# A graph network's head reordered: weights parked unscaled, early sums parked, column degrees off the matrix engine, differences spread

**Trace summary.** One profiled execution on the slowest core, in us unless ns is written; L12 is line 12 of the kernel. 1 busy time (PEld: TensorE's weight loads), 2 busy tenths in 40 slices (PEclk: granted clock), 3 DMA queues, 4 the chain that ended last, 5 costly groups with the idle time before them and its releaser, 6 DMA issues.

```text
span 1147.3 us, 13741 instructions
## 1 busy us (share of the span) xinstructions
PE 1095.7 (96%) x5766; PEld 549.6 (48%) x5766; DVE 646.0 (56%) x982; ACT 351.3 (31%) x516; POOL 68.0 (6%) x73
## 2 busy tenths in 40 slices
PE   4799779989999999999999999999999999999997
PEld 3664334445544444554444545444454544444466
DVE  6643877997725723761561475265157526515777
ACT  2951222013323222332322333222233222222354
POOL 0110000200000002000000200000020000003100
PEclk9799999999999999999999999999999999999998
DMA  8650000000000000000000000000000000003002
GB/s 320 210 232 1 1 0 1 1 0 1 1 1 1 1 1 1 1 1 1 1 1 1 1 1 1 1 1 1 1 1 1 1 1 1 1 1 115 1 1 75
DMA packets 11005, 28.02 MB, mean 24 GB/s; under 512 B 2368, under 2 KB 6080, under 8 KB 8896
## 3 DMA queue, kind: packets, MB, share of 16 engines
q1 hardware_dynamic: 10944, 27.14, 6.4%
HBM read 25.04 MB, written 2.10 MB: 24 GB/s over the span
## 4 chain that ended last, share of the span: by engine, by line
PE 79%; DVE 16%; ACT 3%; DMA 1%; issue 1%; SPq 0%; DVEq 0%; ACTq 0%
PE psum L1326 34%; PE psum L1344 33%; PE psum L1263 4%; PE psum L1424 2%; DVE psum L942 2%; DVE psum L941 1%; PE psum L1206 1%; DVE Xu L879 1%; ACT psum L527 1%; PE psum L1596 1%; DVE Xv L879 1%; DVE Xu L884 1%; DVE Xu L890 1%; DVE Xv L890 1%; DVE Xv L884 1%; DVE Xu L887 1%
## 5 line engine op out<-in xcount | busy, mean ns | idle before, releaser
L1344 PE MATMUL psum<-work,W 128*128 128x512 f16 x2160 | 477.4, 382 | 14.1 <-DVE work L931 5.0
L1344 PEld LDWEIGHTS psum<-work,W 128*128 128x128 f16 x2160 | 212.6, 99 | 269.6 <-issue 15.1
L1326 PE MATMUL psum<-Xv,Lp 128*128 128x512 fp8e4 x896 | 197.3, 379 | 0.0
L1326 PE MATMUL psum<-Xu,Lp 128*128 128x512 fp8e4 x896 | 196.0, 379 | 0.0
L1326 PEld LDWEIGHTS psum<-Xu,Lp 128*128 128x128 f16 x896 | 87.7, 98 | 104.8
L527 ACT ACTIVATE psum<-psum,gate_b,inv 128x512 f32<-128x512 f32 x80 | 60.0, 751 | 254.1 <-DVE psum L942 254.1
L1326 PEld LDWEIGHTS psum<-Xv,Lp 128*128 128x128 f16 x896 | 87.8, 98 | 103.0
L941 DVE SCALAR_TENSOR_TENSOR psum<-work,c_gate,psum 128x512 f32<-128x512 f16 x120 | 89.8, 748 | 22.8 <-PE psum L1344 22.8
L942 DVE SCALAR_TENSOR_TENSOR psum<-work,c_gate,psum 128x512 f32<-128x512 f16 x120 | 90.7, 756 | 4.2
L914 DVE TENSOR_TENSOR work<-psum,work 128x512 f32<-128x512 f32 x16 | 11.1, 692 | 138.7 <-PE psum L1326 138.7
L924 DVE SCALAR_TENSOR_TENSOR work<-work,u_scale 128x512 f16<-128x512 f32 x48 | 36.1, 751 | 87.3 <-ACT work L504 87.3
(11 more groups left out here) (165 smaller groups left out, 841.0 us busy)
## 6 DMA issues: line engine op xcount, KB each, us to landing
work<-adj_dram SPq DMA_DIRECT2D x16, 1024.0 KB, 8.0
Xv<-x_dram SPq DMA_DIRECT2D x8, 256.0 KB, 7.8
Xv<-x_dram SPq DMA_DIRECT2D x4, 512.0 KB, 8.1
out_dram<-Xv SPq DMA_DIRECT2D x8, 256.0 KB, 2.0
Xu<-L_gnn_r_W_dram SPq DMA_DIRECT2D x1, 768.0 KB, 7.0
Xu<-L_gnn_z_W_dram SPq DMA_DIRECT2D x1, 768.0 KB, 8.4
Xu<-L_gnn_h_W_dram SPq DMA_DIRECT2D x1, 768.0 KB, 9.9
Xv<-L_gnn_o_W_dram SPq DMA_DIRECT2D x2, 256.0 KB, 3.4
```

The lines of the kernel that those rows point to most:

```text
L1326: last = mm(bank[SET_BANKS[d][b]], Lp[:, part, piece, i, :], moving(d, p, right, i), start=(fresh and i == 0 and part == HI), stop=(i == H ...
L1344: last = mm(b, W16[:, wp, q, k, m * P:(m + 1) * P], src, start=(first and i == 0 and j == 0), stop=(final and i == len(kts) - 1 and j == 2))
```

**Timings so far.**

- median of 3 runs: 1150.14 us (1149.54 to 1150.39)
- the profiled execution: 1149.19 us, its span 1147.3 us
- PE (matmul) busy: 1095.7 us, 96%
- DVE (VectorE) busy: 646.0 us, 56%
- ACT (ScalarE) busy: 351.3 us, 31%
- POOL (GpSimd) busy: 68.0 us, 6%
- chain that ended last: PE 79%, DVE 16%, ACT 3%, DMA 1%, issue 1%
- first matmul of a group of step 0: 54.35 us
- first product of step 1: 302.62 us

**Reference program.**

```python
h = jnp.maximum(_layernorm(x, axis=-1), 0.0)          # x (2048, 256) f32, adj (2048, 2048) int32 of 0 and 1
# _L0_gnn_ref(h, adj, ...), five steps:
for _ in range(5):
    s_in = state @ in_W.T + in_b
    s_out = state @ out_W.T + out_b
    a_in = Af @ s_in
    a_out = AfT @ s_out
    a = jnp.concatenate([a_in, a_out, state], axis=-1)
    r = jax.nn.sigmoid(a @ r_W.T + r_b)
    z = jax.nn.sigmoid(a @ z_W.T + z_b)
    joined = jnp.concatenate([a_in, a_out, r * state], axis=-1)
    h_hat = jnp.tanh(joined @ h_W.T + h_b)
    state = (1.0 - z) * state + z * h_hat
x = x + (jnp.tanh(state @ o1_W.T + o1_b) @ o2_W.T + o2_b)
h = jnp.maximum(_layernorm(x, axis=-1), 0.0)          # then one more layer with adj @ h[:, 0]
```

**Patch.**

- Combined weights are copied unscaled from PSUM to SBUF (`park_combined`); scaling and splitting come later, among the casts.
- x: GpSimd normalises one chunk, VectorE two, ScalarE one.
- The groups are ordered d first; groups 0 to 7 (the turned adjacency) run before the scale is known, each parked by ScalarE in SBUF (`park_sum`), and 8 to 11 also run before chunk 0. The turns of later rows and of x stand at fixed places inside the groups.
- Column degrees: VectorE adds two halves of a turned tile, ScalarE sums along the row with an accumulator, and GpSimd makes the diagonal tiles.
- The 64 differences have another order; 16 stand before chunk 0, 28 go among the rest of step 0 and 20 into step 1.

```diff
-GROUPS0 = [(p, d, q, f) for p in range(2) for d in range(2) for q in ((0, 1) if p + d == 0 else (1, 0))
+GROUPS0 = [(p, d, q, f) for d in range(2) for p in range(2) for q in ((0, 1) if d == 0 else (1, 0))
            for f in range(FT)]
-GROUP0_BANKS = [0, 1, 2, 4, 7, 0, 1, 2, 0, 1, 2, 3, 0, 1, 2, 3]
+GROUP0_BANKS = [0, 1, 0, 1, 0, 1, 0, 1, 2, 3, 0, 1, 0, 1, 2, 3]
+EARLY = 8
+SPLITS0 = [0, 1, 2, 3, 8, 9, 10, 11, 6, 7, 4, 5, 12, 13, 14, 15]
+TURN_ADJ_AT = {(0, 8): 4, (0, 22): 5, (1, 4): 6, (1, 14): 7, (1, 26): 8, (2, 8): 9, (2, 22): 10,
+               (3, 2): 11, (3, 14): 12, (3, 26): 13, (4, 8): 14, (4, 20): 15}
+TURN_X_AT = {(1, 20): 0, (2, 14): 1, (2, 28): 2, (3, 8): 3, (3, 20): 4, (4, 2): 5, (4, 14): 6, (4, 28): 7}
+SPREAD_AT = {(9, 0): (0, 1), (9, 16): (2, 3), (10, 0): (4, 5), (10, 16): (6, 7)}
+COLUMNS = [c * PER_CHUNK + k for c in ORDER for k in range(PER_CHUNK)]
...
+            def diag_column(n):
+                pool.wait_ge(cols_summed, COLUMNS.index(n) + 1)
+                nc.gpsimd.tensor_scalar(deg[:, 1, tile_cols(0, n // 2, n % 2)], ident16[:, :],
+                                        dcol2[:, n:n + 1], None, ALU.mult).then_inc(diag_out, 1)
...
+            def park_combined(q):
+                act.wait_ge(w_combined, q + 1)
+                for h in range(2):
+                    ins = nc.scalar.activation(wc[q][h], bank[COMBINED_BANKS[q] + h], ACT.Copy)
+                ins.then_inc(wc_parked, 1)
...
+            def sum_column(n):
+                act.wait_ge(cols_folded, COLUMNS.index(n) + 1)
+                nc.scalar.activation(folded[:, n, :].bitcast(F8), folded[:, n, :].bitcast(F8), ACT.Copy,
+                                     accum_out=dcol2[:, n:n + 1], saturate=False).then_inc(cols_summed, 1)
+
+            def park_sum(g):
+                act.wait_ge(sum0_done, g + 1)
+                act.wait_ge(own_w_turned, 3)
+                nc.scalar.activation(early_sum(g), bank[GROUP0_BANKS[g]], ACT.Copy).then_inc(sum0_parked, 1)
...
             take_turned(0)
             take_turned(1)
+            park_combined(0)
             take_turned(2)
+            park_combined(1)
+            cast(0)
             first_norm(1)
-            first_norm(2)
-            first_norm(3)
-            combined(0)
-            combined(1)
-            cast(0)
             first_left(0)
-            first_left(1)
+            park_combined(2)
             cast(1)
             first_left(2)
+            cast(2)
+            cast(3)
+            first_left(1)
             first_left(3)
...
+            def fold_columns(n):
+                nc.vector.tensor_tensor(folded[:, n, :].bitcast(F8).rearrange("p (q n) -> p q n", q=2),
+                                        column_tile(n, 0), column_tile(n, 1), ALU.add,
+                                        saturate=False).then_inc(cols_folded, 1)
...
+            dve.wait_ge(adj_cast, TILES)
+            dve.wait_ge(adj_t_ready, TILES)
+            for n in COLUMNS:
+                fold_columns(n)
+
+            link(nc.vector.tensor_reduce(dtop[:, :], deg_col[:, :], AX.X, ALU.max))
+            dve.wait_ge(cols_summed, TILES)
...
+            PIECES = (T3, T2, T4, T1)
+            BUILD = [(d, p, k, i) for d, p, kinds in
+                     ((1, 0, (T3, T2, T4)), (0, 0, PIECES), (1, 0, (T1,)), (1, 1, (T3, T2, T4)),
+                      (0, 1, PIECES), (1, 1, (T1,))) for k in kinds for i in range(4)]
...
-                        if K < 2:
+                        if K < 4:
                             build(1)
...
+            build(3)
+            largest_degree()
             dve.wait_ge(u_scale_ready, 1)
...
-            for g in range(8, 16):
-                build(5)
-                split_uv0(g)
+            for i in range(8, 12):
+                split_uv0(i)
+                build(1)
+            for i in range(12, 16):
+                build(4)
+                split_uv0(i)
             chunk(2)
             chunk(3)
...
                 chunk(CHUNKS * t)
                 chunk(CHUNKS * t + 1)
+                between(len(BUILD))
...
             turn_w(0)
+            turn_w(1)
             combine(0)
-            turn_w(1)
+            turn_w(2)
...
-            pe.wait_ge(wc_split, 1)
             combine(2)
+            turn_own_w(0)
+            pe.wait_ge(rwt_ready, 3)
             turn_adj(0)
-            turn_adj(1)
-            pe.wait_ge(sigma_ready, 1)
             bias_sums()
...
+            for g in range(12):
+                whole_group0(g)
             pe.wait_ge(wc_split, 3)
...
+            pe.wait_ge(scales_ready, 1)
             chunk(0)
             chunk(1)
-            for g in range(8, 16):
+            for g in range(12, 16):
                 whole_group0(g)
```

More of the change, by code:

```diff
@@ L72 @@
 COMBINED_BANKS = [2, 4, 2]
-OWN_W_BANKS = [4, 5, 1]
+OWN_W_BANKS = [4, 2, 3]
 X_BANKS = [2, 3]
@@ L153, in gnn_kernel @@
         top_diag16 = Lp[:, LO, S4, 0, :]
+        wc = [[Lp[:, (2 * q + h) // 3, S2 + (2 * q + h) % 3, :, :].rearrange("p t n -> p (t n)").bitcast(F32)
+               for h in range(2)] for q in range(3)]
+        sums = [Xu[:, p, T2:T2 + 2, :].rearrange("p k n -> p (k n)").bitcast(F32).rearrange(
+            "p (s n) -> p s n", s=4) for p in range(2)]
+        folded = work[:, 0:8192].rearrange("p (s n) -> p s n", s=TILES)
         late = Xv[:, :, :, :, :].rearrange("p c t k n -> p (c t k n)")
@@ L197, in gnn_kernel @@
         w_combined = sem("w_combined")
+        wc_parked = sem("wc_parked")
         wc_hi = sem("wc_hi")
@@ L204, in gnn_kernel @@
         h0_ready = sem("h0_ready")
+        h0_pool = sem("h0_pool")
         x_turned = sem("x_turned")
@@ L224, in gnn_kernel @@
         pool_chain = sem("pool_chain")
-        x_built = sem("x_built")
+        x_built = [sem(f"x_built{n}") for n in range(4)]
         done = {k: sem(f"done_{k}") for k in PRODUCT}
@@ L305, in gate_bank, with early_sum, column_tile @@
             return bank[RZ_BANKS[pos % 2 if q != Z else 1 - pos % 2][m]]
+        def early_sum(g):
+            p, d, q, f = GROUPS0[g]
+            return sums[p][:, 2 * q + f, :]
+        def column_tile(n, p):
+            return Xu8[:, p, n // HALF:n // HALF + 3:2, (n % HALF) // 2, :, n % 2]
         def x_piece(d, p, piece):
@@ L370, in diag_row, with first_norm @@
                                         deg_col[:, pos:pos + 1], None, ALU.mult).then_inc(diag_in, 1)
+            def diag_column(n):
+                pool.wait_ge(cols_summed, COLUMNS.index(n) + 1)
+                nc.gpsimd.tensor_scalar(deg[:, 1, tile_cols(0, n // 2, n % 2)], ident16[:, :],
+                                        dcol2[:, n:n + 1], None, ALU.mult).then_inc(diag_out, 1)
+            def first_norm(c):
+                pool.wait_ge(norms_ready, 1)
+                for j in range(4 * c, 4 * c + 4):
+                    ins = nc.gpsimd.tensor_scalar(xs[:, j, :], xs[:, j, :], mv[:, j, 0:1], rstd[:, j:j + 1],
+                                                  ALU.subtract, ALU.mult)
+                ins.then_inc(pool_chain, 1)
+                pool.wait_ge(pool_chain, 1)
+                nc.gpsimd.tensor_scalar(xs[:, 4 * c:4 * c + 4, :], xs[:, 4 * c:4 * c + 4, :], 0.0, None,
+                                        ALU.max).then_inc(h0_pool, 1)
             def combine_state(t):
@@ L391, in _ @@
             pool.wait_ge(ident16_ready, 1)
+            first_norm(2)
             pool.wait_ge(c_ready, 1)
@@ L426, in take_turned @@
                                      ACT.Copy).then_inc(rwt_ready, 1)
+            def park_combined(q):
[3 more added lines that the diff above has]
+                ins.then_inc(wc_parked, 1)
             def combined(q):
-                b = COMBINED_BANKS[q]
-                act.wait_ge(w_combined, q + 1)
                 act.wait_ge(sigma_ready, 1)
-                nc.scalar.activation(W16[:, HI, q, 0:4, :].rearrange("p k n -> p (k n)"),
-                                     psum[:, b:b + 2, :].rearrange("p b n -> p (b n)"), ACT.Copy,
-                                     scale=sigma[:, q:q + 1]).then_inc(wc_hi, 1)
+                act.wait_ge(wc_parked, q + 1)
+                for h in range(2):
+                    ins = nc.scalar.activation(W16[:, HI, q, 2 * h:2 * h + 2, :].rearrange("p k n -> p (k n)"),
+                                               wc[q][h], ACT.Copy, scale=sigma[:, q:q + 1])
+                ins.then_inc(wc_hi, 1)
             def own_weights(q):
@@ L450, in first_left @@
                 f, h, piece = FIRST_LEFT[i]
-                act.wait_ge(h0_ready, 1)
-                act.wait_ge(h0_scaled, 2 * h + 1)
+                act.wait_ge(h0_ready, h + 1)
+                if h == 0:
+                    act.wait_ge(h0_scaled, 1)
+                else:
+                    act.wait_ge(h0_pool, 1)
                 nc.scalar.activation(Lp[:, HI, piece, :, :], xs[:, HALF * h:HALF * h + HALF, f * P:(f + 1) * P],
@@ L593, in _ @@
             take_turned(1)
+            park_combined(0)
```

(226 more changed lines are left out.)

81 lines of the change are left out of this document (31 added, 50 removed).

**Effect.** Faster: a run takes 1.0% less time than it did.

The changed kernel took 1139.57 us as the median of 5 runs (1134.68 to 1142.58), the kernel before 1150.14 us (1149.54 to 1150.81, 5 runs): a ratio of 0.990, 95% interval 0.9871 to 0.993, so 10.6 us faster. The profiled execution took 1140.52 us, its span 1138.7 us.

What follows compares the result with a forecast made beforehand. The prediction took the matrix engine, starting late and then waiting, to bound the head up to step 1. Minus 12, 7 and 7, plus 1, 3 and 5 gave minus 17 us: 1133 us, 8 in 10 within 1124 to 1143.

Steps and rivals of the forecast that it cites:

- An earlier start: In the head: weights parked unscaled and row casts some 8 us earlier let group 0 start at about 42 us, minus 12 us.
- Column sums off the matrix engine: In the head: the column sums leave the matrix engine, minus 7 us (7.7 busy, slightly overlapped).
- A wait of 3 us for the largest degree: In the head: sixteen VectorE folds, 20 us from near 82 us, fit almost exactly under groups 5 to 7; plus 3 us.
- One pair of turned tiles moved behind the start: In the head: one pair of turned x tiles moves behind the start of group 0, plus 1 us.
- Seven us of waits gone at the gates: At the first gates: most differences no longer stand ahead, so of waits of 4.84, 4.96 and a small one, minus 7 us.
- Step 1 pays 5 us for nine differences: Step 1, after its second chunk: nine differences (11 us) in one block, just before the transposed half needs its own; plus 5 us.
- strongest way to the other side: Group 0 held to its old start, degree chain and step 1 differences costing 13 us each: about 1156 us; slower given 0.06.

**Why the prediction had the direction right and the gain too large.**

The forecast was 17 us, to 1133 us, within 1124 to 1143; measured were 10.6 us, to 1139.57 us. **The main cause of the gain:** the sums of step 0 start 9.0 us earlier (45.34 instead of 54.35 us), because combined weights are parked unscaled (the matrix engine waited 5.55 us for scaled ones before, and no longer does) and rows are cast earlier, and the column sums, worth about 6.5 us, are off the matrix engine. **The main cause of the shortfall:** a block of nine differences of adjacency pieces, which VectorE builds in step 1 for the fast products, gives back 8.8 us; with the block taken apart and nothing else changed the kernel took 1128.39 us instead of 1139.57, and 8.8 us of this stand in the trace at that place.

- *An earlier start, group 0 at 42 us instead of 54.35, minus 12 us.* It was 9.0. The first cast of rows began even earlier than forecast (22.3 us, 32.7 before), but the estimate overlooked that the bias sums wait for a load queued behind four tiles of rows (3.40 us), that they then run mostly at half clock (9.30 us for 48 small matmuls, 5.48 before), and that ScalarE waits 3.8 us for GpSimd's norm before it casts the third tile. With the bias loads ahead of x, group 0 started at 43.4 us (46.3 in the same kernel run beside it), now behind waits of 3.4 and 0.9 us for casts. That the start passes on to the end was right in kind: delayed by 5.7 us, it moved the first gates by 4.35 us and the median by 3.5.
- *Column sums off the matrix engine, minus 7 us.* Right. Leaving 14 of 16 tiles' sums out of the kernel before saved 5.65 us, so all 16 are worth some 6.5 us.
- *A wait of 3 us for the largest degree, behind sixteen folds on VectorE.* It did not come, by a margin of 1 us: the folds began at 92.9 us and not near 82, but took 1.2 us each, as read from the differences, the diagonal of the largest degree was made at 113.2 us, and the matrix engine reached it at 114.2 us.
- *One pair of turned tiles moved behind the start, plus 1 us.* The count was short. It was two pairs of x and one tile of rows: 5 blocks of about 0.44 us, 2.2 us.
- *Seven us of waits gone at the gates.* The net came out near by luck, since two errors cancelled. In the first two chunks and before them 14.1 us of waits went (2.22, 4.84, 1.04, 1.07 and 4.96), twice the count. But the differences came back at chunk 2, whose waits rose from 4.13 to 8.50 us, and at the turns at the start of step 1 (3.04 us, none before), where VectorE runs late; that this comes of the differences placed in chunks 2 and 3 was not tried. That makes minus 6.7.
- *Step 1 pays 5 us for nine differences in one block after its second chunk.* The place was foreseen, the price was not: this is the term most undersized, by nearly 4, for the stretch grew by 8.8 us, of which the wait was 7.03 us and half clock behind it 1.6. The matrix engine needed the fifth difference of the block, which was done at 392.7 us; VectorE began the block only at 386.98 us, behind the last update, 4.8 us after the products had begun.
- *Half clock behind each wait* was no term at all. From the start of group 0 to the end of step 1 the waits sum to 19.2 us in the kernel before and 19.4 in the changed one: they moved, they did not go (14.1 us at the gates and two of 0.47 went; 4.4 at chunk 2, 3.04, 7.03 and one of 0.82 came). But the stretches at half clock cost more after (by the lengthened lines about 9.7 us against 5.0), among them 3.0 us on the first matmuls of group 0, which ran at full clock before. At the end of the kernel, from 1060 us on, the waits grew by 1.9 us (3.9 to 5.8) and the half clock shrank by 1.4.

Together, from the traces: minus 9.0 (start), minus 6.5 (columns), plus 2.2 (turned tiles), plus 0.2 (waits), plus 4.7 (half clock) is minus 8.4, beside the 8.6 us between the two spans. The profiled execution of the changed kernel is 0.95 us above its median and that of the kernel before 0.95 us below (1149.19 against 1150.14), which makes up the rest to 10.6. The repeat of the changed kernel gave 8.4 us.

The prediction's strongest way to the other side, 13 us each for the degree chain and for step 1 with no earlier start, adds up by its own terms to about 1163 us (1150 plus 26 and 1, minus 14), not to the 1156 it gives.

The waits of VectorE at chunk 2 could not be bought off by moving work on: with eight of its sixteen differences moved from there into step 1, beside the block taken apart, the kernel took 1127.56 us against 1128.39, as waits of 0.9 to 2.0 us came up in step 1. So what could be had for little was the block; that the rest is how full VectorE is fits these two runs, but other orders of the differences were not tried.

How much of the early start belongs to the parked weights and how much to the order of casts and norms was not tried alone.

**What to carry to other kernels.**

When work is spread off a critical stretch, each place it goes to needs the same question as the place it left: when is the first piece needed, and how late does the engine arrive there already? Sum all waits of the limiting engine before and after: here a change that removed 14 us of them had the same sum at the end of step 1, and only the earlier start and the removed matmuls were kept. Ask of small loads that an early step needs whether they stand behind a large stream in the queue: moved ahead, they started group 0 some 2 to 3 us earlier here, though the gain at the end was not clear of the scatter. And look at the longest instruction of a group, not only at its mean.

**What the runs showed of the hardware.**

After some waits of the matrix engine the granted clock stood at its lower level, 1.2 GHz, for a few microseconds of full work; what this cost behind a wait of 2.2 us or more was between nothing (2.24 us, with the block taken apart) and nearly 3 us (3.04 us, in the repeat of the changed kernel). The windows of PE in the changed kernel (start:end, length, busy and count, granted clock, DMA share, GB/s):

```profile
34.00:38.00 4.00, 4.00 (x20) 0.50 0.45 190
...
46.00:50.00 4.00, 4.00 (x17) 0.50 0.96 318
...
58.00:62.00 4.00, 3.42 (x22) 1.00 0.88 305
```

Eight matmuls of 512 columns took 3.57 us there, 0.42 us from one to the next against 0.22 us (46.78 us for 216). The Trainium skill, "TensorE: Matmul & The Clock Gate", Part 1, gives 426.7 ns and 215.7 ns from start to start for 512 columns at the two levels; the trace agrees. The same section says that the number of slow matmuls at the start varies from run to run. These runs fit that: the changed kernel's times spread over 7.9 us and its mean granted clock from 0.978 to 0.984, the fastest runs at the highest clock, while the kernel before spread over 1.3 us, and over 2.1 us in each of two later sets. That the half clock makes the whole of this spread was not shown.

Unexpected was what 48 matmuls of one column each, back to back, did to the clock. In the changed kernel they began at 29.57 us, behind the wait of 3.40 us, with the clock at 1.00 (28 to 30 us); it fell to 0.50 by 32 us and stayed there to the end of their 9.3 us. With the bias loads early no wait stood before them, and it fell too, from 1.00 before 30 us to 0.50 from 32 us on. In the kernel before they ran at 1.00 from 40.5 to 45 us, and the clock was at 0.50 right behind them (46 to 48 us). So these runs show it falling during or right behind such a block, and in none did the block raise it.

GpSimd's diagonals of 128 x 128 took 0.64 us each for the row degrees (median of sixteen). For the column degrees, one took 16.26 us: it began at 95.41 us, among VectorE's sixteen folds, and ended at 111.67, half a microsecond after the last fold (111.16). The other fifteen took 0.64 us at least and 1.0 on average, and VectorE's folds stayed at 1.2 us. So the mean of 1.96 us in the listing above describes none of them.

```profile
92.92 18.24 DVE L896 TENSOR_TENSOR work<-Xu 128x1024 fp8e4<-128x1024 fp8e4 x16
95.41 16.26 POOL L404 TENSOR_SCALAR work<-ident,dcol 128x128 f16<-128x128 f16 x1 [14.46 <-ACT work L520]
```

The same 16.26 or 16.27 us stand in the traces of the repeat, of the later start, of the early bias loads and of both runs with the block taken apart. The Trainium skill, "GPSIMD Engine Reference", section 1, says that GpSimd shares its SBUF interface with VectorE and contends with VectorE instructions of two SBUF inputs; the trace fits that, though no run took the folds away, and here it was GpSimd that paid, for the whole row of folds and not for one. It cost the matrix engine nothing here: the last diagonal was done at 126 us, the first gates began at 142.77 with no wait. GpSimd's norm of a 128 x 256 tile took 1.7 us where VectorE took 0.48 us at the same time.
